# Five of seven stage changes of a one-core kernel: one semaphore in place of block exit, semaphore clearing and barrier

## The chip, the cores and the metric

The kernel runs on one core of a Trainium2 chip. The metric is the device time of one execution in microseconds, median over runs. Engines are written as the profile writes them: PE is TensorE, PEld its weight loads, DVE VectorE, ACT ScalarE, POOL GpSimd, SP SyncE; a q behind a name (POOLq) is the engine's sequencer, whose waits, branches and drains are not counted as busy time.

## The reference

A small language-model tower in float32, 64 x 128 tokens of width 128:

```python
h = tok(x, w)                                    # table lookup
h = h + attn0(layernorm(h), Wk, bk, Wq, bq, Wv, bv)          # causal, softmax over queries
h = h + ffn0(layernorm(h), Wr, br, Wgate, bgate, W1, W3, W2) # 16 experts in 4 groups, gated
h = h + attn1(layernorm(h), Wqkv, Wr, Wo, ...)   # 8 heads, relative positions
h = h + ffn1(layernorm(h), W_hash, W1, b1, W2, b2)           # 64 experts, picked by hash
```

## The kernel before, in words

`tower` calls seven functions one after the other; each is a stage. They are `layer0_attention` (lookup, attention, routing; GpSimd scatters rows to the DRAM buffer XS0), `layer0_experts` (131 blocks of 128 gathered rows, two experts a block, GpSimd gathers and scatters every block, then 20 units that repair class boundaries), `layer0_combine` (sums, norm, position scores; SyncE stores them to BD), `layer1_attention`, `layer1_project` (projection, hash routing, scatter to XS1), `layer1_experts` (32 pairs of experts, scatter to YT1) and `layer1_combine` (load, average, add, store the output). Data go from stage to stage through DRAM, so a stage may begin only when the stores of the one before it have landed. I call the places between stages joints: joint 1 lies between layer0_attention and layer0_experts, joint 6 between layer1_experts and layer1_combine, joint 7 is the end of the program.

Every stage opens a block of its own (`nc.Block()` at the head of the stage). In it each engine has a body: a straight list of instructions with waits on semaphores written by hand. The stage's `with ctx:` line (346, 1088, 1402, 1667, 2019, 2311, 2497) is also where its block ends, and there every engine runs a DRAIN and then waits until all five have reported to a common semaphore; GpSimd collects the reports and answers. Then `end_stage` follows: on line 137 GpSimd drains and clears the semaphores of the stage in ranges, and on line 139 comes a second barrier of the same kind, with one more DRAIN for each engine. After it the bodies of the next stage start.

The last instruction of GpSimd's body in a stage that scatters is a wait until its scatters have landed (`pool.wait_ge(sent[...])` or `out[r]`), SyncE's in layer0_combine is a wait for its stores. Such a last wait stands in the trace on the branch that leaves the body (COMPARE_BRANCH, recorded with the `with ctx:` line): its start is the moment when the wait was met.

Of the next stages' first work these lines matter: 1203 (GpSimd clears a tile) and 1163 (its gathers, `fetch`), 1258 (PE's first transpose in layer0_experts), 1450 (SyncE's loads of layer0_combine), 1501 (VectorE's window), 2070 and 2075 (first work of layer1_project), 2342 and 2447 (first load and first transpose of layer1_experts), 2513 (ScalarE's loads of layer1_combine).

Of the kernel before, what the change touches and what calls it, by code (L numbers as in the profile page):

```python
# [8 lines left out]
F32 = mybir.dt.float32  # L9
BF16 = mybir.dt.bfloat16  # L10
I32 = mybir.dt.int32
# [4 lines left out]
P = 128  # L16
D = 128
# [4 lines left out]
HID = 512  # L22
E0, G0, EPG0 = 16, 4, 4
# [14 lines left out]
ROW = D + 2  # L38
# [85 lines left out]
class Signals:  # L124
# [8 lines left out]
        self.of_stage += own.values()  # L133
        return own | {n: self.ctx.enter_context(self.nc.semaphore(n)) for n in dma.split()}

    def end_stage(self):
        self.nc.clear_and_free_semaphores(self.of_stage)
        self.of_stage = []
        self.nc.all_engine_barrier()


MATES = EPG0 * (EPG0 - 1) // 2
# [11 lines left out]
TABLES0 = 3  # L154
# [20 lines left out]
WORKS = BLOCKS0 + SEAMS0  # L175
# [3 lines left out]
def tower(nc, A, out, stop=None):  # L179
    ctx = ExitStack()  # L180

    sems = Signals(nc, ctx)

    def dram(name, shape, dt=F32):
        return nc.dram_tensor(name, shape, dt, kind="Internal").ap()

    XS0 = dram("XS0", (ROWS0, ROW0))
    PLAN0 = dram("PLAN0", (P, TABLES0 * 2), I32)
    YT0 = dram("YT0", (TOKENS * PICKS0, D))
    BD = dram("BD", (P, TILES + 1, HEADS * TILES))  # L190
    XN3 = dram("XN3", (TOKENS, D))
    XS1 = dram("XS1", (FILLS * FILL_X, ROW))
    YT1 = dram("YT1", (FILLS * FILL_Y, D))

    with ctx:
        def keep(name, shape, dt=F32):
            return ctx.enter_context(nc.sbuf_tensor(name, shape, dt))

        banks = ctx.enter_context(nc.psum_tensor("ps", [P, 8, 512], F32))
        ps = [banks[:, i, :] for i in range(8)]  # L200
        H = keep("H", [P, TILES, D])
        ident = keep("ident", [P, P])
        before = keep("before", [P, P], BF16)
        ones = keep("ones", [P, P], BF16)

        with ExitStack() as c0:
            def sb0(name, shape, dt=F32):
                return c0.enter_context(nc.sbuf_tensor(name, shape, dt))
            filler = sb0("filler", [P, ROW])
            plan = sb0("plan", [1, P, TABLES0, 2], I32)  # L210
            source = sb0("source", [P, WORKS], I32)
            w1 = sb0("w1", [P, E0, HID])
            w3 = sb0("w3", [P, E0, HID])
            w2 = sb0("w2", [P, E0, HID // P, D])
            layer0_attention(nc, A, sems, ps, H, ident, before, ones, filler, w1, w3, w2, plan, source, PLAN0, XS0)
            sems.end_stage()
            if stop == "A":
                return
            layer0_experts(nc, sems, ps, ident, filler, plan, source, w1, w3, w2, XS0, YT0, XS1, YT1)
            sems.end_stage()  # L220
            if stop == "C":
                return
        with ExitStack() as c1:
            wnT = c1.enter_context(nc.sbuf_tensor("wnT", [P, P, TILES], F32))
            layer0_combine(nc, A, sems, ps, H, ident, wnT, YT0, BD)
            sems.end_stage()
            if stop == "D":
                return
            readT = c1.enter_context(nc.sbuf_tensor("readT", [P, P, TILES], F32))
            layer1_attention(nc, A, sems, banks, ident, wnT, readT, BD)  # L230
            sems.end_stage()
            layer1_project(nc, A, sems, ps, H, ident, before, ones, readT, XN3, XS1)
            sems.end_stage()
            if stop == "E":
                return
        layer1_experts(nc, A, sems, ps, ident, XS1, YT1)
        sems.end_stage()
        layer1_combine(nc, sems, H, YT1, out)
        sems.end_stage()


def route_top2(dve, V, step, s, u, small, prob, rank, first, second, work, pair, picks, logit, total, row, fresh, taken,
# [92 lines left out]
    dve.wait_ge(s["r_slots"], made(u))  # L335


def layer0_attention(nc, A, sems, ps, H, ident, before, ones, filler, w1, w3, w2, plan, source, PLAN0, XS0):


    ctx = ExitStack()
# [4 lines left out]
    with ctx:  # L346
        def sb(name, shape, dt=F32):
# [84 lines left out]
        s = sems("a_const a_made a_fill a_dests a_steps a_st a_mv a_ve a_rstd a_xn a_pT a_xT a_pQ a_pK a_pV a_qT a_kT "  # L432
                 "a_pL a_max a_prob a_den a_rsum a_vs a_pR a_h a_st1 a_mv1 a_ve1 a_rstd1 a_shift1 a_xn1 a_pT1 a_x1T a_pG a_logit "
                 "r_worth r_spread r_a r_less r_exp r_b r_chosen r_fresh r_carry r_low r_high r_tags r_counted r_c r_slots t_step "
                 "t_table t_seam t_reached t_source",
                 dma="a_load a_xload a_spare a_expw a_got0 a_got1 a_got2 a_got3 a_got4 a_got5 a_got6 a_got7 "
                     "a_sent0 a_sent1 a_sent2 a_sent3 a_sent4 a_sent5 a_plan")
        got = [s[f"a_got{r}"] for r in range(8)]
        sent = [s[f"a_sent{r}"] for r in range(RING)]
        n_load = 10  # L440
        blk = ctx.enter_context(nc.Block())

        def done(n):

# [628 lines left out]
                    gates(n - 4)  # L1073


def layer0_experts(nc, sems, ps, ident, filler, plan, source, w1, w3, w2, XS0, YT0, XS1, YT1):


    ctx = ExitStack()
# [8 lines left out]
    with ctx:  # L1088
        def sb(name, shape, dt=F32):
# [14 lines left out]
        s = sems("e_pT e_xT e_w1s e_w3s e_p1 e_p3 e_gate e_g e_py e_y e_tags e_places e_clean",  # L1104
                 dma="e_rest e_x0 e_x1 e_x2 e_x3 e_filled e_out0 e_out1 e_out2 e_out3 e_had0 e_had1 e_had2 e_had3")
        landed = [s[f"e_x{r}"] for r in range(RING)]
        out = [s[f"e_out{r}"] for r in range(RING)]
        had_in = [s[f"e_had{r}"] for r in range(RING)]
        pT, py = ps[0], [ps[1], ps[6], ps[7]]
        p1, p3 = [ps[2], ps[3]], [ps[4], ps[5]]  # L1110
        blk = ctx.enter_context(nc.Block())

        def done(n):

# [278 lines left out]
                if v - 2 >= MAIN:  # L1393
                    summed(v - 2)

def layer0_combine(nc, A, sems, ps, H, ident, wnT, YT0, BD):

    ctx = ExitStack()  # L1400
    RING = 4
    with ctx:
        def sb(name, shape, dt=F32):
# [23 lines left out]
        pT, pQ, pR, pB = ps[0], ps[1], ps[2], ps[4:8]  # L1427
        COUNT = TILES // QUAD
        n_load = 6
        blk = ctx.enter_context(nc.Block())  # L1430

        def done(n):

# [35 lines left out]
        @blk.gpsimd  # L1469
        def _(pool):  # L1470
            nc.gpsimd.memset(power[:], -0.5)
            nc.gpsimd.memset(window[:], 0.0)
            nc.gpsimd.memset(headmask[:], 1.0).then_inc(s["d_const"], 1)
            pool.wait_ge(s["d_const"], 1)

            nc.gpsimd.affine_select(out=headmask[:], in_=headmask[:], compare_op=ALU.is_ge, fill=0.0, base=0,
                                    pattern=[[-DH, HEADS]], channel_multiplier=1).then_inc(s["d_const"], 1)
            pool.wait_ge(s["d_const"], 2)
            nc.gpsimd.affine_select(out=headmask[:], in_=headmask[:], compare_op=ALU.is_ge, fill=0.0, base=DH - 1,
                                    pattern=[[DH, HEADS]], channel_multiplier=-1).then_inc(s["d_const"], 1)  # L1480
            for n in range(-2, COUNT + 2):
                if 0 <= n < COUNT:
                    pool.wait_ge(s["d_ve"], done(n))
                    reuse(pool, s["d_wn"], n, 2)
                    reuse(pool, s["d_shift"], n, 2)
                    nc.gpsimd.tensor_tensor(rstd[:, n % 2].rearrange("p a j -> p (a j)"),
                                            ve[:, n % 2].rearrange("p a j -> p (a j)"), power[:],
                                            ALU.pow).then_inc(s["d_rstd"], 1)
                if 0 <= n - 2 < COUNT:
                    m = n - 2  # L1490
                    pool.wait_ge(s["d_wT"], done(m))
                    nc.gpsimd.tensor_copy(wnT[:, :, m * QUAD:(m + 1) * QUAD],
                                          wT[:, m % 2].rearrange("d i b -> d b i")).then_inc(s["d_wnT"], 1)

        @blk.vector
        def _(dve):
# [154 lines left out]
                    summed(n)  # L1651


def layer1_attention(nc, A, sems, banks, ident, wnT, readT, BD):


    ctx = ExitStack()
    OCT = 8
    PAIRS = OCT // 2
    COUNT = P // 2  # L1660
# [6 lines left out]
    with ctx:  # L1667
# [24 lines left out]
        pOT = banks[:, 4, 0:P]  # L1692
        summed = pO.rearrange("p (c x) -> p c x", c=CH)
        n_load = 4
        blk = ctx.enter_context(nc.Block())

        def done(n):

# [311 lines left out]
    dve.wait_ge(s["h_slots"], made(u))  # L2010


def layer1_project(nc, A, sems, ps, H, ident, before, ones, readT, XN3, XS1):


    ctx = ExitStack()
    RING = 6
    DEEP = 4
    with ctx:
# [37 lines left out]
        blk = ctx.enter_context(nc.Block())  # L2057

        def done(n):

# [238 lines left out]
                    hashed(n + 2)  # L2299


def layer1_experts(nc, A, sems, ps, ident, XS1, YT1):


    ctx = ExitStack()
# [5 lines left out]
    with ctx:  # L2311
# [17 lines left out]
        blk = ctx.enter_context(nc.Block())  # L2329

        def done(n):

# [157 lines left out]
                    down(2 * q)  # L2490


def layer1_combine(nc, sems, H, YT1, out):

    ctx = ExitStack()
    RING = 4
    with ctx:
# [9 lines left out]
        blk = ctx.enter_context(nc.Block())  # L2507
# [52 lines left out]
```

## Time and profile before

| what | value |
|---|---|
| median of 3 runs | 1961.01 us (1959.53 to 1961.54) |
| the profiled execution, its own time | 1958.28 us |
| its span, first to last instruction | 1956.6 us |
| PE busy | 1639.8 us, 84% |
| DVE, POOL, ACT busy | 1074.6, 963.3, 888.9 us |
| granted TensorE clock, mean | 0.905 of full |

The span is 1.7 us shorter than the execution's own time, which lies 2.7 us below the median of the runs. Busy shares are means over seven stages with different limits; at a joint nothing is busy, so the joints are to be read from the sequencers' rows and from the timeline, with their times from the span's start.

### The profile page before, as it was taken

What the parts mean: (1) busy time and instruction counts of PE and PEld (TensorE: products, weight loads), DVE (VectorE), ACT (ScalarE), POOL (GpSimd) and SP (SyncE); (2) the same over time, 40 slices, a digit from 0 to 9 for tenths busy, and PEclk for the clock granted to TensorE, in tenths of its full rate; (3) what the DMA queues carried; (4) which work ended last, traced back from release to release, by engine and by line L of the source; (5) the groups of instructions that cost most, each with busy time, mean ns of one, the idle gap of its engine ahead of it and who ended that gap; (6) DMA issues with size and microseconds to landing.
All of it is one profiled execution on the core that took longest, in us unless ns stands there. A gap on an engine that the chain in (4) does not pass through costs nothing. (4 is left out here: it accounts for less than half of the span.)

```text
span 1956.6 us, 45023 instructions
## 1 busy us (share of the span) xinstructions
PE 1639.8 (84%) x13854; PEld 1424.3 (73%) x13854; DVE 1074.6 (55%) x3456; ACT 888.9 (45%) x1800; POOL 963.3 (49%) x1000
## 2 busy tenths in 40 slices
PE   5888509999999999999999597999666349999990
PEld 3655409999999999999999264666555338888870
DVE  3688765555555555555553693888578602222224
ACT  3655304444454444444442484666444224444430
POOL 7888763333333455333337451333177725555450
PEclk9989759999999999999999698999766569999995
DMA  4333212221221222111201474333011057666638
GB/s 118 108 98 115 71 50 63 53 51 52 63 53 53 58 67 73 52 51 51 62 25 47 160 272 150 100 104 94 9 53 32 14 151 201 183 167 164 178 100 262
DMA packets 202823, 187.34 MB, mean 96 GB/s; under 512 B 26855, under 2 KB 169333, under 8 KB 200674
## 3 DMA queue, kind: packets, MB, share of 16 engines
q1 hardware_dynamic: 163872, 129.55, 23.4%
q0 software_dynamic: 30128, 46.52, 8.0%
q10 hardware_dynamic: 8594, 8.40, 1.3%
q8 instruction: 121, 1.98, 0.4%
q14 instruction: 108, 0.88, 0.1%
HBM read 114.46 MB, written 78.99 MB: 99 GB/s over the span
## 5 line engine op out<-in xcount | busy, mean ns | idle before, releaser
L1198 POOL DMA_INDIRECT YT<-e_y_t,e_place x131 | 132.9, 1015 | 382.9 <-DVE e_y_t L1368 374.8
L1270 PE MATMUL ps<-w,e_g_t 128*128 (+1 forms) x2256 | 300.6, 276 | 0.5 <-issue 0.5
L1299 ACT ACTIVATE e_gate_t<-ps 128x512 f32<-128x512 f32 x282 | 168.4, 597 | 267.3 <-PE ps L1239 264.2
L1239 PE MATMUL ps<-e_xT,e_w1s 128*128 128x128 f32 x2096 | 277.9, 276 | 0.4 <-ACT e_xT L1306 0.4
L1246 PE MATMUL ps<-e_xT,e_w3s 128*128 128x128 f32 x2096 | 277.3, 276 | 0.0
L1270 PEld LDWEIGHTS ps<-w,e_g_t 128*128 128x128 f32 x2256 | 274.3, 192 | 3.0 <-issue 1.4
L1239 PEld LDWEIGHTS ps<-e_xT,e_w1s 128*128 128x128 f32 x2096 | 256.0, 193 | 0.7 <-ACT e_xT L1306 0.7
L1246 PEld LDWEIGHTS ps<-e_xT,e_w3s 128*128 128x128 f32 x2096 | 255.7, 193 | 0.0
L2369 POOL DMA_INDIRECT YT<-i_y_t,i_place x160 | 155.4, 971 | 179.7 <-DVE i_y_t L2427 84.9
L1354 DVE TENSOR_TENSOR e_g_t<-e_gate_t,ps 128x512 f32<-128x512 f32 x282 | 193.6, 687 | 44.8 <-PE ps L1246 38.9
L2393 ACT ACTIVATE i_h_t<-ps,i_b_t 128x320 f32<-128x320 f32 x256 | 132.0, 527 | 183.4 <-PE ps L2458 181.9
L1292 ACT COPY e_w1s<-w 128x512 f32 x262 | 162.0, 618 | 78.4 <-issue 74.5
L1163 POOL DMA_INDIRECT e_x<-XS,source x131 | 145.3, 1109 | 42.9 <-issue 39.0
L1336 DVE COPY e_share<-e_x 128x1 f32 x262 | 37.6, 154 | 227.3 <-issue 227.3
L2089 POOL DMA_INDIRECT XS<-g_rows,h_slot x128 | 124.8, 975 | 69.4 <-issue 39.2
L1325 DVE COPY e_w3s<-w 128x512 f32 x262 | 112.2, 428 | 77.4 <-issue 73.6
L2458 PE MATMUL ps<-i_xT_t,i_w 128*128 128x320 f32 x512 | 153.5, 444 | 1.0 <-DVE i_xT_t L2407 1.0
L513 POOL DMA_INDIRECT XS<-rows,r_slot x128 | 127.8, 998 | 37.1 <-issue 35.6
L2469 PEld LDWEIGHTS ps<-i_w,i_h_t 128*128 128x128 f32 x1024 | 121.9, 192 | 5.0
L2469 PE MATMUL ps<-i_w,i_h_t 128*128 128x128 f32 x1024 | 124.6, 275 | 0.0
L2458 PEld LDWEIGHTS ps<-i_xT_t,i_w 128*128 128x128 f32 x512 | 93.6, 193 | 37.9 <-issue 6.7
L1736 POOL TENSOR_TENSOR f_S<-f_S,f_mx 128x512 f32<-128x512 f32 x64 | 66.7, 1043 | 108.1 <-DVE f_mx L1818 108.1
(315 smaller groups left out, 2828.0 us busy)
## 6 DMA issues: line engine op xcount, KB each, us to landing
i_w<-in_L_ffn_W SPq DMA_DIRECT2D x64, 512.0 KB
f_bd<-BD SPq DMA_DIRECT2D x128, 128.0 KB, 2.6
BD<-d_pos SPq DMA_DIRECT2D x15, 1024.0 KB, 4.9
w<-in_L_ffn_W SPq DMA_DIRECT2D x48, 256.0 KB, 3.3
XS<-filler SPq DMA_DIRECT2D x32, 325.0 KB
i_x<-XS SPq DMA_DIRECT2D x64, 130.0 KB
YT<-filler SPq DMA_DIRECT2D x32, 256.0 KB
d_got<-YT SPq DMA_DIRECT2D x16, 512.0 KB, 6.0
```

Of the source, the lines that this page charges most:

```text
L1163: nc.gpsimd.indirect_dma_start(out=x[:, n % RING, :].bitcast(I32), out_offset=None, in_=XS0.bitcast(I32), in_offset=bass.IndirectOffsetOnA ...
L1198: nc.gpsimd.indirect_dma_start(out=YT0, out_offset=bass.IndirectOffsetOnAxis(ap=place[:, n % RING:n % RING + 1], axis=0), in_=y[:, n % RIN ...
L1239: last = nc.tensor.matmul(p1[p][:, bass.ts(c, P)], of, xT[:, n % 2, :], start=True, stop=True)
L1246: last = nc.tensor.matmul(p3[p][:, bass.ts(c, P)], of, xT[:, n % 2, :], start=True, stop=True)
L1270: last = nc.tensor.matmul(py[v % 3][:, 0:D], g[:, p, c, :], w2[:, e, c, :].rearrange("p o d -> p (o d)"), start=(c == 0), stop=(c == CH - 1))
L1292: nc.scalar.copy(w1s[:, p, :], w1[:, bass.ds(e, 1), :].rearrange("p o h -> p (o h)")).then_inc(s["e_w1s"], 1)
L1299: nc.scalar.activation(gate[:, p], p1[p][:], ACT.Silu).then_inc(s["e_gate"], 1)
L1354: V.tensor_tensor(g[:, p].rearrange("p c t -> p (c t)"), gate[:, p], p3[p][:], ALU.mult).then_inc(s["e_g"], 1)
L2369: nc.gpsimd.indirect_dma_start(out=YT1, out_offset=bass.IndirectOffsetOnAxis(ap=place[:, r, t:t + 1], axis=0), in_=y[:, r, t, :], in_offse ...
L2393: nc.scalar.activation(h[:, n % 4, c, :], p1[c][:, 0:CAP1], ACT.Gelu, bias=b1[:, n, c:c + 1]).then_inc(s["i_h"], 1)
L2458: nc.tensor.matmul(p1[c][:, 0:CAP1], w1[:, q % RING, e, bass.ts(c, P)], xT[:, q % 2, e, :], start=True, stop=True).then_inc(s["i_p1"], 1)
L2469: last = nc.tensor.matmul(pY[e][:, bass.ts(t, D)], h[:, k, c, bass.ts(t, P)], w2[:, r, e, c, :], start=(c == 0), stop=(c == CH - 1))
```

## The change

The seven blocks become two: one for the three stages of layer 0, one for the four of layer 1. Where a block used to end inside a layer (joints 1, 2, 4, 5 and 6), `meet` now adds five short bodies: SyncE and GpSimd raise one semaphore directly, ScalarE, VectorE and TensorE raise it from a DRAIN, and each engine waits until it stands at 5. Joints 3 and 7 keep block end, clearing and barrier (`clear`, the old `end_stage`), and now clear the semaphores of three or four stages at a time. GpSimd's body in layer0_combine gets one more wait, for its own last copy. The early returns for `stop` go away.

```diff
+def meet(blk, met):
+    @blk.sync
+    def _(sp):
+        sp.sem_inc(met, 1)
+        sp.wait_ge(met, ENGINES)
+    @blk.gpsimd
+    def _(pool):
+        pool.sem_inc(met, 1)
+        pool.wait_ge(met, ENGINES)
+    @blk.scalar
+    def _(act):
+        act.drain().then_inc(met, 1)
+        act.wait_ge(met, ENGINES)
...
@@ tower @@
+        met = sems("met_rows met_experts")
+        with nc.Block() as blk:
...
-            layer0_attention(nc, A, sems, ps, H, ident, before, ones, filler, w1, w3, w2, plan, source, PLAN0, XS0)
-            sems.end_stage()
+                layer0_attention(nc, blk, A, sems, ps, H, ident, before, ones, filler, w1, w3, w2, plan, source, PLAN0, XS0)
+                meet(blk, met["met_rows"])
...
+                meet(blk, met["met_experts"])
...
+            layer0_combine(nc, blk, A, sems, ps, H, ident, wnT, YT0, BD)
+        sems.clear()
+        met = sems("met_attention met_project met_layer1")
+        with nc.Block() as blk:
...
+            layer1_attention(nc, blk, A, sems, banks, ident, wnT, readT, BD)
+            meet(blk, met["met_attention"])
+            layer1_project(nc, blk, A, sems, ps, H, ident, before, ones, readT, XN3, XS1)
+            meet(blk, met["met_project"])
+            c1.close()
+            layer1_experts(nc, blk, A, sems, ps, ident, XS1, YT1)
+            meet(blk, met["met_layer1"])
+            layer1_combine(nc, blk, sems, H, YT1, out)
+        sems.clear()
@@ every stage @@
-        blk = ctx.enter_context(nc.Block())
@@ layer0_combine, GpSimd's body @@
+            pool.wait_ge(s["d_wnT"], COUNT)
```

## Rows read from the trace of the kernel before

**Rows 1.** Joint 1, sequencer rows of line 346 (count, ns, first and last start in us)
```profile
L346 DVEq DRAIN  x1: 353/353/353, 277.5 to 277.5; - x1
L346 POOLq COMPARE_BRANCH  x1: 38/38/38, 286.0 to 286.0; - x1
L346 POOLq DRAIN  x1: 3989/3989/3989, 286.1 to 286.1; - x1
```

**Rows 2.** Timeline around joint 1 (start us, length us, engine, line, operation)
```profile
291.15 0.52 POOL L1203 MEMSET e_had<- 128x512 f32 x1 [6.63 <-POOLq L139]
291.95 1.01 POOL L1163 DMA_INDIRECT e_x<-XS,source  x1 [0.28 <-POOL e_had L1203]
294.51 0.48 PE L1258 MATMUL ps<-ident,e_x 128*128 128x128 f32 x1 [47.08 <-DMA e_x<-XS,source]
```

**Rows 3.** Joints 2, 5 and 6, sequencer rows of lines 1088, 2019, 2311
```profile
L1088 POOLq COMPARE_BRANCH  x1: 38/38/38, 1079.9 to 1079.9; - x1
L1088 POOLq DRAIN  x1: 4057/4057/4057, 1080.0 to 1080.0; - x1
...
L2019 POOLq COMPARE_BRANCH  x1: 33/33/33, 1575.9 to 1575.9; - x1
...
L2311 POOLq COMPARE_BRANCH  x1: 38/38/38, 1911.1 to 1911.1; - x1
L2311 POOLq DRAIN  x1: 4955/4955/4955, 1911.3 to 1911.3; - x1
```

**Rows 4.** Timeline, first instruction after joints 2, 4, 5 and 6, and PE after joint 5
```profile
1084.82 0.34 SPq L1450 DMA_DIRECT2D d_gamma<-in_L_attn_ln_gamma  x1
...
1379.78 0.10 POOL L2075 MEMSET g_eps<- 128x1 f32 x1 [6.97 <-POOLq L139]
...
1581.12 0.33 SPq L2342 DMA_DIRECT2D i_b_t<-in_L_ffn_b  x1
...
1592.21 1.11 PE L2447 MATMUL ps<-ident,i_x 128*128 128x128 f32 x4 [38.35 <-DMA i_b<-in_L_ffn_b]
...
1916.91 8.47 ACTq L2513 DMA_DIRECT2D j_got<-YT  x6
```

**Rows 5.** Joint 4, sequencer rows of line 1667
```profile
L1667 ACTq DRAIN  x1: 294/294/294, 1378.6 to 1378.6; - x1
```

**Rows 6.** Joint 3, sequencer rows of line 1402
```profile
L1402 POOLq DRAIN  x1: 1164/1164/1164, 1183.6 to 1183.6; - x1
...
L1402 SPq COMPARE_BRANCH  x1: 33/33/33, 1195.9 to 1195.9; - x1
```

**Rows 7.** All joints, sequencer rows of line 137 (clearing)
```profile
L137 POOLq DRAIN  x11: 59/76/148, 290.3 to 1956.1; - x11
L137 POOLq EVENT_SEMAPHORE_RANGE_CLEAR  x11: 45/88/332, 290.5 to 1956.2; - x11
```

**Rows 8.** Joint 1, sequencer rows of line 139 (the barrier after clearing)
```profile
L139 POOLq DRAIN  x1: 40/40/40, 290.9 to 290.9; - x1
L139 SPq EVENT_SEMAPHORE  x1: 17/17/17, 291.1 to 291.1; - x1
```

**Rows 9.** Timeline of POOL in layer0_attention
```profile
29.15 0.94 POOL L489 DMA_INDIRECT H<-in_L_tok_w,xidx  x1 [0.30 <-issue]
30.09 0.22 POOL L520 MEMSET filler<- 128x129 f32 x1
```

**Rows 10.** Windows around PE's restarts (us, busy and count of PE, PEld, DVE, ACT, POOL, then clock)
```profile
294.50:298.00 3.50, 3.13 (x13) 2.84 (x14) 0.41 (x3) 1.42 (x3) 1.91 (x2) 0.50 0.63 156
298.00:302.00 4.00, 4.00 (x38) 4.00 (x37) 2.15 (x4) 1.95 (x5) 0.00 (x0) 0.99 0.39 76
...
1595.00:1598.00 3.00, 3.00 (x7) 1.82 (x7) 0.00 (x0) 1.05 (x2) 0.00 (x0) 0.50 1.05 260
```

**Rows 11.** The page's groups (busy us, mean ns, idle before and releaser) and its instruction queue
```profile
L1198 POOL DMA_INDIRECT YT<-e_y_t,e_place x131 | 132.9, 1015 | 382.9 <-DVE e_y_t L1368 374.8
...
q8 instruction: 121, 1.98, 0.4%
```

More of the change, by code:

```diff
@@ L134, in __call__, with clear @@
         return own | {n: self.ctx.enter_context(self.nc.semaphore(n)) for n in dma.split()}
-    def end_stage(self):
+    def clear(self):
         self.nc.clear_and_free_semaphores(self.of_stage)
@@ L139, in end_stage, with _ @@
         self.nc.all_engine_barrier()
+ENGINES = 5
+def meet(blk, met):
[11 more added lines that the diff above has]
+        act.wait_ge(met, ENGINES)
+    @blk.vector
+    def _(dve):
+        dve.drain().then_inc(met, 1)
+        dve.wait_ge(met, ENGINES)
+    @blk.tensor
+    def _(pe):
+        pe.drain().then_inc(met, 1)
+        pe.wait_ge(met, ENGINES)
 MATES = EPG0 * (EPG0 - 1) // 2
@@ L204, in tower @@
         ones = keep("ones", [P, P], BF16)
[L206 to L214, printed above, removed]
-            layer0_attention(nc, A, sems, ps, H, ident, before, ones, filler, w1, w3, w2, plan, source, PLAN0, XS0)
-            sems.end_stage()
[L217 to L222, printed above, removed]
@@ L223, in tower, with sb0 @@
-        with ExitStack() as c1:
+        met = sems("met_rows met_experts")
+        with nc.Block() as blk:
+            with ExitStack() as c0:
+                def sb0(name, shape, dt=F32):
+                    return c0.enter_context(nc.sbuf_tensor(name, shape, dt))
+                filler = sb0("filler", [P, ROW])
+                plan = sb0("plan", [1, P, TABLES0, 2], I32)
+                source = sb0("source", [P, WORKS], I32)
+                w1 = sb0("w1", [P, E0, HID])
+                w3 = sb0("w3", [P, E0, HID])
+                w2 = sb0("w2", [P, E0, HID // P, D])
+                layer0_attention(nc, blk, A, sems, ps, H, ident, before, ones, filler, w1, w3, w2, plan, source, PLAN0, XS0)
+                meet(blk, met["met_rows"])
+                layer0_experts(nc, blk, sems, ps, ident, filler, plan, source, w1, w3, w2, XS0, YT0, XS1, YT1)
+                meet(blk, met["met_experts"])
+            c1 = ctx.enter_context(ExitStack())
@@ L224, in tower @@
             wnT = c1.enter_context(nc.sbuf_tensor("wnT", [P, P, TILES], F32))
[L225 to L228, printed above, removed]
+            layer0_combine(nc, blk, A, sems, ps, H, ident, wnT, YT0, BD)
+        sems.clear()
+        met = sems("met_attention met_project met_layer1")
+        with nc.Block() as blk:
             readT = c1.enter_context(nc.sbuf_tensor("readT", [P, P, TILES], F32))
-            layer1_attention(nc, A, sems, banks, ident, wnT, readT, BD)
@@ L231, in tower @@
[L231 to L239, printed above, removed]
+            layer1_attention(nc, blk, A, sems, banks, ident, wnT, readT, BD)
+            meet(blk, met["met_attention"])
+            layer1_project(nc, blk, A, sems, ps, H, ident, before, ones, readT, XN3, XS1)
@@ L335, in route_top2, with layer0_attention @@
     dve.wait_ge(s["r_slots"], made(u))
-def layer0_attention(nc, A, sems, ps, H, ident, before, ones, filler, w1, w3, w2, plan, source, PLAN0, XS0):
+def layer0_attention(nc, blk, A, sems, ps, H, ident, before, ones, filler, w1, w3, w2, plan, source, PLAN0, XS0):
     ctx = ExitStack()
@@ L1073, in _, with layer0_experts @@
                     gates(n - 4)
-def layer0_experts(nc, sems, ps, ident, filler, plan, source, w1, w3, w2, XS0, YT0, XS1, YT1):
+def layer0_experts(nc, blk, sems, ps, ident, filler, plan, source, w1, w3, w2, XS0, YT0, XS1, YT1):
     ctx = ExitStack()
@@ L1110, in layer0_experts @@
         p1, p3 = [ps[2], ps[3]], [ps[4], ps[5]]
-        blk = ctx.enter_context(nc.Block())
         def done(n):
@@ L1394, in _, with layer0_combine @@
                     summed(v - 2)
-def layer0_combine(nc, A, sems, ps, H, ident, wnT, YT0, BD):
+def layer0_combine(nc, blk, A, sems, ps, H, ident, wnT, YT0, BD):
     ctx = ExitStack()
@@ L1429, in layer0_combine @@
         n_load = 6
-        blk = ctx.enter_context(nc.Block())
         def done(n):
@@ L1651, in _, with layer1_attention @@
                     summed(n)
-def layer1_attention(nc, A, sems, banks, ident, wnT, readT, BD):
+def layer1_attention(nc, blk, A, sems, banks, ident, wnT, readT, BD):
     ctx = ExitStack()
@@ L1694, in layer1_attention @@
         n_load = 4
-        blk = ctx.enter_context(nc.Block())
         def done(n):
@@ L2010, in route_buckets, with layer1_project @@
     dve.wait_ge(s["h_slots"], made(u))
-def layer1_project(nc, A, sems, ps, H, ident, before, ones, readT, XN3, XS1):
+def layer1_project(nc, blk, A, sems, ps, H, ident, before, ones, readT, XN3, XS1):
     ctx = ExitStack()
@@ L2299, in _, with layer1_experts @@
                     hashed(n + 2)
-def layer1_experts(nc, A, sems, ps, ident, XS1, YT1):
+def layer1_experts(nc, blk, A, sems, ps, ident, XS1, YT1):
     ctx = ExitStack()
@@ L2328, in layer1_experts @@
         n_dma = 10
-        blk = ctx.enter_context(nc.Block())
         def done(n):
@@ L2490, in _, with layer1_combine @@
                     down(2 * q)
-def layer1_combine(nc, sems, H, YT1, out):
+def layer1_combine(nc, blk, sems, H, YT1, out):
     ctx = ExitStack()
@@ L2506, in layer1_combine @@
         N = TILES // QUAD
-        blk = ctx.enter_context(nc.Block())
         @blk.scalar
```

1 line of the change is left out of this document (removed).

## The prediction, made before the changed kernel was run

> **What bounds the kernel now.** I read the page first, and it shows PE busy 84% of the span, but the change touches no computation; what it touches lies between stages, where nothing computes. So the views to read are the sequencers' rows of the lines where blocks end, the timeline around the joints, and the line of the clearing. At joint 1 VectorE, the last of the other four, drains at 277.5, and they all then wait. GpSimd's last wait, for its scatters to land, is met at 286.0, and it is the last of the five [rows 1]. Its DRAIN at the block's end then takes 3.99 us, although its scatters have landed, and the first instruction of the next stage starts at 291.15 [rows 1, 2]. The reader is to see that 5.15 us pass on GpSimd with no work in them, and that nothing else covers them: the other four are waiting for GpSimd. PE resumes at 294.51, released by the gather that GpSimd issued at 291.95, after its memset at 291.15 [rows 2]. So joint 1 lies whole on the path. The same pattern stands at joints 2, 5 and 6, with DRAINs of 4.06 us at joint 2 and 4.96 us at joint 6 (joint 5 taken as 4.0) behind the landing wait [rows 3]. Joint 4 differs: GpSimd scatters nothing in that stage, and ScalarE is the last to arrive, its DRAIN ending at 1378.6 + 0.3 = 1378.9 [rows 5].
>
> **What the change removes.** From the moment the last engine is ready to the first instruction of the next stage, before:
>
> - joint 1: 291.15 - 286.0 = 5.15 us [rows 1, 2]
> - joint 2: 1084.82 - 1079.9 = 4.92 us [rows 3, 4]
> - joint 4: 1379.78 - 1378.9 = 0.88 us [rows 4, 5]
> - joint 5: 1581.12 - 1575.9 = 5.22 us [rows 3, 4]
> - joint 6: 1916.91 - 1911.1 = 5.81 us [rows 3, 4]
>
> Together 21.98 us. Each is made of the DRAIN of GpSimd (not at joint 4), a barrier, the clearing and a second barrier.
>
> **What it adds at these joints.** GpSimd leaves its body by a branch, raises the semaphore, and every engine leaves the meeting by a branch that carries the wait. From branch to next instruction the rows show 0.15 us (286.0 to 286.1, 1079.9 to 1080.0, 1911.1 to 1911.3) [rows 1, 3]. From the last drain of the second barrier at 290.9 to the release at 291.1 is 0.2 us for three semaphore steps [rows 8], so I take 0.1 for one increment that the others see. Two branches and one increment are 0.15 + 0.1 + 0.15 = 0.4 us; at joint 4, where the DRAIN of ScalarE exists already and I count from its end, one increment and one branch, rounded to 0.2. The bounds are 0.1 (an increment alone) and, if code behind the branch must be fetched, more (a rival below). Added: 4 x 0.4 + 0.2 = 1.8 us. So these five joints give 21.98 - 1.8 = 20.2 us.
>
> **What it moves.** The clearing does not go away. Eleven pairs of DRAIN and range clear stand on line 137, with medians of 76 and 88 ns and a longest of 148 and 332 ns, which is joint 1 with the most semaphores [rows 7]. Two pairs are joint 3's and one joint 7's; eight pairs belong to the five joints and now run at joints 3 and 7, where GpSimd is on the path. One long pair is 0.48 us, seven short ones 7 x 0.164 = 1.15 us, and some 0.03 us between each of the 16 instructions is 0.4 us: 2.0 us. Bounds: 1.0 if neighbouring ranges merge, 2.5 if they are cut finer. Net gain 20.2 - 2.0 = 18.2 us.
>
> **What costs nothing, and under what cover.** GpSimd's new wait in layer0_combine is for a copy that its DRAIN of 1183.6 already waited out, and SyncE's stores land only at 1195.9 [rows 6]; without that cover it would cost the end of one copy, about 1 us. GpSimd's DRAIN comes back at joint 7, behind the meeting of joint 6: there it runs from the landing at 1911.1 on while layer1_combine loads and stores until near the span's end, some 39 us, and all it would need is 5 us [rows 3]. At joint 3 GpSimd's last scatters landed 104 us before its DRAIN, which took 1.2 us [rows 3, 6]. What is queued behind the meeting wait is the whole next stage on every engine, as it was behind the barrier; no load of a later stage is moved ahead of it. SyncE and GpSimd skip their drains, but their bodies end in waits for landings, so no wait is lost that another would have to take up.
>
> **Does GpSimd start at once without its drain?** In layer0_attention a memset starts at 30.09, the instant the indirect DMA of 29.15 ends (29.15 + 0.94) [rows 9]. So an ordinary GpSimd operation does not have to pay 4 us behind an indirect DMA, and I count the DRAINs as gone, not as postponed.
>
> **The clock.** PE is granted half speed through these joints and gets full speed back some us after it resumes: at joint 1 between 294.5 and 298 the clock is 0.50, then 0.99; at joint 5 PE resumes at 1592.2 and the clock is 0.50 until about 1598 [rows 4, 10]. The delays, 3.5 and 6 us, differ by 2.5 us, and work done at half speed takes twice as long, so an earlier restart may give or cost 1.3 us at a joint that PE's work follows. For joints 1, 2 and 5 together I expect nothing, and 3 us either way.
>
> **The sum.** The profiled execution had a span of 1956.6 and took 1958.28. Less 18.2 that is a span of 1938.4 and an execution of 1940.1. It lay 2.7 us below the median of the runs, so the median to expect is 1961.0 - 18.2 = 1942.8 us. The bounds of the pieces (joints 0.1 to 0.4 us each: +1.3 us of gain; clearing: +1.0 or -0.5; clock: 3 either way) give this case its own range, 1942.8 - 5.3 = 1937.5 to 1942.8 + 3.5 = 1946.3.
>
> **Rivals.**
>
> *Upkeep comes back at joint 1.* The DRAIN may be time that GpSimd needs to settle its finished DMAs, and then its next indirect DMA would take it. Against it: the memset above, and a mean of 1.015 us over 131 scatters, nearly all of them issued after earlier ones had landed [rows 11]. If it comes back it costs only where GpSimd's first gather is the way to PE, which is joint 1; at joint 2 the first PE work waits for SyncE's loads, at joint 5 for SyncE's, and at joint 6 GpSimd has no work [rows 4]. That is one DRAIN, 4.0 us [rows 1]: 1946.8 us. Chance 0.10.
>
> *The jump costs a fetch.* At a barrier the waiting engines have the code behind it at hand; here the wait stands on a branch, and the target may not be there. Nearest rows: a packet of the instruction queue takes 0.4% x 16 x 1956.6 / 121 = 1.0 us [rows 11], and the gather of 291.95 released PE 2.6 us later [rows 2], a whole round trip. Five joints at 1.0 to 2.6 us cost 5 to 13 us, around 9: 1951.8 us. Against it: GpSimd's branches went on after 0.15 us [rows 1, 3]. Chance 0.08. The Trainium skill (Runtime: NRT & Kernel Launch, section Instruction fetch mechanics) has this as a rule: a taken branch whose target is not among the two pages held forces a fetch. By that rule the time would be this rival's if the bodies lie apart, and the forecast's if each follows the last in its engine's list; the 0.15 us of those branches agree with targets that were held.
>
> *Slower: the queue of GpSimd's DMAs is never emptied.* Before, the longest run of indirect DMAs without a DRAIN is layer0_experts, 131 gathers and 131 scatters [rows 11] and, by its loops, three times 20 more, so 322. Without joint 1's DRAIN layer0_attention's 64 lookups and 128 scatters stand before them: 514. If room runs out beyond some number above 322, each later one waits. GpSimd has 382.9 us idle before its 131 scatters, 2.9 us a block, against a busy 1.0 us for each of the two DMAs of a block [rows 2, 11]. It becomes the bound of a block only if each of the two takes 1.5 us more, and the 18.2 us are gone when the excess over that passes 0.28 us in each of the some 65 blocks left after the 322nd. At 0.35 us it gives 1942.8 + 23 = 1966 us. No row shows a limit. Chance 0.03.
>
> *No change that can be measured.* The 4 to 5 us of the DRAINs would have to be a wait for memory that the next stage's first accesses then meet instead, at all four joints, 17 us in all: 1959.8 us. Against it: each DRAIN starts only when the scatters have landed [rows 1, 3]. Chance 0.02.
>
> **How the numbers follow.** My forecast has 0.77. The measurement tells from no change what differs by over 0.2%, 3.9 us. Faster: the forecast and the first two rivals, 0.95; same 0.02; slower 0.03. The range for 8 in 10: from 1937.5, the low end of the forecast's own range, to 1949, which takes in the first rival and the cheap end of the second.
>
> **What would show it.** Right: GpSimd's rows on the five lines have no DRAIN of 4 us; from its landing wait to the first instruction of the next stage 0.4 us at joints 1, 2, 5, 6, and 0.2 at joint 4; eight more clears at the two places that keep them; stage lengths between joints as before within 1 us. Wrong: a first gather after joint 1 later than 1.3 us behind the joint, a gap over 1 us at a joint on every engine (fetch), indirect DMAs longer than 1.1 us late in layer0_experts, or stages that have grown by what the joints lost.

## The result, and the profile after

| | before | changed |
|---|---|---|
| median of the runs | 1960.8 us (1959.5 to 1961.5, 4 runs) | 1939.1 us (1938.3 to 1940.0, 4 runs) |
| profiled execution | 1958.28 us, span 1956.6 | 1940.03 us, span 1938.3 |
| mean granted TensorE clock | 0.905 | 0.907 |

The ratio of the changed kernel to the one before is 0.9893, with a 95% interval of 0.9881 to 0.9905. That is faster, inside the range of 1937.5 to 1949 us, and 3.7 us below the forecast of 1942.8. The profiled span fell by 18.3 us, where 18.2 were forecast.

First, GpSimd's rows at the meetings in the changed kernel (line 152 is the branch that ends its body, 154 its increment). They answer to [rows 1, 3].

```profile
L152 POOLq COMPARE_BRANCH  x4: 33/33/38, 286.4 to 1898.0; - x4
...
L152 POOLq COMPARE_BRANCH  x1: 33/33/33, 1075.4 to 1075.4; - x1
L152 POOLq COMPARE_BRANCH  x1: 33/33/33, 1566.8 to 1566.8; - x1
...
L154 POOLq EVENT_SEMAPHORE  x5: 17/17/17, 286.6 to 1898.2; - x5
...
L159 ACTq DRAIN  x1: 296/296/296, 1371.7 to 1371.7; - x1
```

There is no DRAIN in them. The next view is the changed kernel's timeline right behind joints 1, 2, 4, 5 and 6, which answers to [rows 2, 4].

```profile
286.77 1.28 ACT L1312 ACT_TABLE_LOAD   x1 [47.18 <-POOLq L154]
286.86 0.53 POOL L1229 MEMSET e_had<- 128x512 f32 x1 [1.91 <-POOLq L154]
...
290.21 0.48 PE L1284 MATMUL ps<-ident,e_x 128*128 128x128 f32 x1 [42.37 <-DMA e_x<-XS,source]
...
1075.70 0.34 SPq L1475 DMA_DIRECT2D d_gamma<-in_L_attn_ln_gamma  x1
...
1372.15 0.34 SPq L2094 DMA_DIRECT2D g_wo<-in_L_attn_Wo  x1
...
1567.17 0.33 SPq L2365 DMA_DIRECT2D i_b_t<-in_L_ffn_b  x1
...
1578.80 1.12 PE L2470 MATMUL ps<-ident,i_x 128*128 128x128 f32 x4 [34.01 <-DMA i_b<-in_L_ffn_b]
...
1898.38 1.00 ACTq L2535 DMA_DIRECT2D j_got<-YT  x2
```

From the last engine's arrival to the first instruction of the next stage, the rows now give 286.86 - 286.4 = 0.46, 1075.70 - 1075.4 = 0.30, 1372.15 - 1372.0 = 0.15, 1567.17 - 1566.8 = 0.37 and 1898.38 - 1898.0 = 0.38 us, together 1.7 us, where the five joints of before took 21.98. (At joint 1 I count to GpSimd's memset, as before; ScalarE's table load starts 0.09 us ahead of it.) PE follows joint 1 by 290.21 - 286.86 = 3.35 us; before it was 294.51 - 291.15 = 3.36 [rows 2]. Nothing of the DRAIN came back in the first gather.

What is left of drains and clearing: lines 238 and 257 are the ends of the two blocks, line 137 is the clearing. They answer to [rows 3, 6, 7].

```profile
L238 POOLq DRAIN  x1: 4066/4066/4066, 1177.3 to 1177.3; - x1
...
L238 SPq COMPARE_BRANCH  x1: 33/33/33, 1187.4 to 1187.4; - x1
...
L257 POOLq DRAIN  x1: 4959/4959/4959, 1898.4 to 1898.4; - x1
...
L257 SPq COMPARE_BRANCH  x1: 38/38/38, 1936.7 to 1936.7; - x1
...
L137 POOLq DRAIN  x7: 55/83/147, 1187.7 to 1937.9; - x7
L137 POOLq EVENT_SEMAPHORE_RANGE_CLEAR  x7: 45/156/350, 1187.9 to 1938.0; - x7
```

Both long DRAINs are still there, 4.07 and 4.96 us, but SyncE arrives 10 and 38 us after they start, so they cost nothing. The first of them is odd: GpSimd's last scatter landed some 100 us earlier. The clearing has 7 pairs where it had 11, with longer medians. Joint 3 runs from SyncE's arrival at 1187.4 to the first instruction at 1189.10, 1.7 us; before it was 1197.00 - 1195.9 = 1.1. Joint 7 takes 1938.3 - 1936.7 = 1.6 us, before 1956.6 - 1955.8 = 0.8. The moved clearing costs 1.4 us.

The joints and the clearing together give 21.98 - 1.7 - 1.4 = 18.9 us, against 18.3 of the span. The stages between them make up the rest. Windows over layer1_project and layer0_combine, first of before, then of the changed kernel (stretch, its length, busy and count of PE, PEld, DVE, ACT, POOL, then clock, DMA share, GB/s):

```profile
1379.78:1574.64 194.86, 106.78 (x528) 96.32 (x528) 131.90 (x560) 76.22 (x113) 125.49 (x133) 0.63 0.09 27
1084.82:1191.71 106.89, 89.42 (x350) 54.48 (x350) 84.06 (x306) 72.90 (x144) 48.72 (x37) 0.90 0.66 228
```

```profile
1372.19:1565.59 193.40, 104.78 (x528) 94.16 (x528) 133.22 (x560) 76.16 (x113) 125.50 (x133) 0.64 0.09 28
1075.70:1184.16 108.46, 91.01 (x350) 55.20 (x350) 84.19 (x306) 72.94 (x144) 47.33 (x37) 0.88 0.65 224
```

layer1_project is 1.5 us shorter at a slightly higher clock, layer0_combine 1.6 us longer at a slightly lower one, with the same instructions. (Up to SyncE's arrival at joint 3 layer0_combine is only 0.6 us longer, 111.7 against 111.1, as the wait for its stores is shorter.) The other stages moved by 0.1 to 1.0 us.

### The profile page after: what moved, and what is told of

Its sections match the earlier page's. It is cut to its first block and busy times, and to the rows that moved or that the text cites. A ratio compares the mean times of both kernels' runs of the same rounds, so it can differ in the third digit from the quotient of the medians.

```text
span 1938.3 us, 44956 instructions
## 1 busy us (share of the span) xinstructions
PE 1641.0 (85%) x13854; PEld 1423.1 (73%) x13854; DVE 1075.3 (55%) x3456; ACT 889.6 (46%) x1800; POOL 963.2 (50%) x1000
## 5 line engine op out<-in xcount | busy, mean ns | idle before, releaser
L1224 POOL DMA_INDIRECT YT<-e_y_t,e_place x131 | 132.8, 1014 | 382.1 <-DVE e_y_t L1394 382.1
```

The lines of the kernel that those rows point to most:

```text
L1224: nc.gpsimd.indirect_dma_start(out=YT0, out_offset=bass.IndirectOffsetOnAxis(ap=place[:, n % RING:n % RING + 1], axis=0), in_=y[:, n % RIN ...
```

## The experiments

**The changed kernel again**, unaltered, with a profile of its own.

> The changed kernel once more, unaltered, beside the kernel before, for a second pair of traces. The joints' rows account for 19.0 us (20.4 at joints 1, 2, 4, 5, 6 less 1.4 of clearing moved to joints 3 and 7), the medians differ by 21.7. Theory A (the rest, 2.7 us, is scatter of the stages' lengths between executions): the difference of the medians falls between 18 and 22, and stage lengths move by up to 1.5 us with no stage shorter in both executions. Theory B (a stage gained something of its own): the same stage, layer1_project (1.4 us shorter in the first trace), is again over 1 us shorter.

Measured: 1938.8 us (1938.1 to 1940.5, 4 runs) against 1960.15 for before, ratio 0.9891, interval 0.9874 to 0.9907. The profiled execution took 1940.45 us. The result repeats: the medians differ by 21.3 us. But layer1_project is again 1.4 us shorter than in before, 193.43 us against 194.86, so what theory B said of it came, and theory A's "no stage shorter in both" fell. That it gained something of its own does not follow from this; the runs below return to it.

**One part undone: GpSimd's DRAIN back in the meeting.**

```diff
@@ meet, GpSimd's body @@
-        pool.sem_inc(met, 1)
+        pool.drain().then_inc(met, 1)
```

> The changed kernel, with GpSimd's increment in the meeting put on a DRAIN again. Theory A (the four DRAINs of 4 to 5 us on GpSimd are the bulk of the gain): 17.0 us slower than the changed kernel, at joints 1, 2, 5 and 6 alone, some 1956 us, and the DRAINs at joints 3 and 7 fall from 4.1 and 5.0 us to about 1 us and below. Theory B (the DRAIN is a by-product of the block's end and clearing): under 3 us slower.

Measured: 1955.8 us (1953.9 to 1956.7, 10 runs), ratio 0.9975, interval 0.9966 to 0.9985, span 1954.6. The sequencer's row of the DRAIN in this kernel:

```profile
L154 POOLq DRAIN  x5: 1149/3985/4956, 286.3 to 1909.6; - x5
```

One by one they took 3.98, 4.05, 1.15 (joint 4, hidden), 3.98 and 4.96 us. The four that count sum to 16.97, and the median rose by 16.95 us over the changed kernel's. The profiled span rose by 16.3, as stages moved too, by up to 2.1 us (layer1_project, 195.5 us against 193.4). So the DRAIN is 17 of the 19 us, and no stage covers it. The DRAINs at joints 3 and 7, 4.07 and 4.96 us in the changed kernel, fell to 0.05 us each, as theory A has it: no indirect DMA stands between them and the DRAIN before.

**One part alone: before's seven blocks, without GpSimd's drain at their ends.** This asks whether the first DRAIN of the clearing, on line 137, would inherit the 4 us.

```diff
@@ every stage of the kernel before @@
-        blk = ctx.enter_context(nc.Block())
+        blk = ctx.enter_context(nc.Block(no_gpsimd_drain=True))
```

> The kernel before with its seven blocks, clearing and barriers, only that the blocks end without GpSimd's DRAIN. Theory A (the time is upkeep that the first DRAIN after indirect DMAs has to pay, whichever it is): the DRAIN ahead of the clearing on line 137 takes the 4 to 5 us instead, and the kernel stays within 1 us of the kernel before. Theory B (it is a wait for something that passes, or belongs to the block's end): 17 us faster, 1943 us.

Measured: 1943.3 us (1942.4 to 1944.5), ratio 0.9914, interval 0.9897 to 0.9931, span 1942.4. The clearing's rows:

```profile
L137 POOLq DRAIN  x11: 55/65/149, 287.6 to 1941.9; - x11
L137 POOLq EVENT_SEMAPHORE_RANGE_CLEAR  x11: 45/88/332, 287.8 to 1942.0; - x11
```

Theory A fell: the clearing's own DRAINs, now the first behind 128 to 322 indirect DMAs, take 0.15 us and less. A kernel that changes one argument per block has 16.9 us of the gain by the medians, and its joints' rows add up to 5.0 us where they were 21.98. Its profiled span fell by 14.2 only, with stages nearly 3 us longer in sum.

**The other part alone: clearing only at joints 3 and 7**, with before's blocks and their drains.

```diff
@@ tower, behind each of the stages of joints 1, 2, 4, 5 and 6 @@
-            sems.end_stage()
```

> The kernel before with its seven blocks and their DRAINs, but the clearing and the second barrier only at joints 3 and 7, as in the changed kernel. From the rows of before, clearing and second barrier take 0.86, 0.57, 0.76, 0.92 and 0.53 us at joints 1, 2, 4, 5 and 6, 3.6 us together; 1.4 of it comes back at joints 3 and 7. Theory A (parts add up): 2.2 us faster than before, with all four long DRAINs in place. Theory B (the clearing is what costs): over 10 us faster.

Measured: 1954.6 us (1953.4 to 1957.9, 10 runs), ratio 0.9976, interval 0.9966 to 0.9985, span 1952.7. The span is 3.9 us shorter and the median 5.6, where the joints' rows account for 1.9. Of the other 2.0 us of the span, layer1_project gives all:

```profile
1378.16:1570.97 192.81, 104.23 (x528) 93.58 (x528) 131.55 (x560) 76.25 (x113) 125.33 (x133) 0.65 0.09 28
```

It took 192.8 us at a clock of 0.65, before 194.9 at 0.63. Over four kernels the length and the clock of this stage go together: 195.5 at 0.60 (DRAIN back), 194.9 at 0.63, 193.4 at 0.64 (changed), 192.8 at 0.65. Nothing in the stage's code differs between them; only its start does. Whether the clock makes the length was not tried by itself.

**Before again, and the changed kernel a third time**, one profiled execution each.

> The kernel before, unaltered, for a second trace of it. The first trace of before comes from an execution of 1958.28 us, 1.9 below the median of 19 runs. Theory A (the 2.3 us between the joints' 19.0 and the medians' 21.3 are that trace's short stages): a span of about 1958.5 us here, joints as in the first trace within 0.2 us each, and 2 us more in the stages. Theory B (the joints give more than their rows show): the span is 1956 to 1957 again, with the median still near 1960.

> The changed kernel a third time, for the same comparison: joints within 0.1 us of the first two traces of it, stages within 1.5 us, layer1_project at 193.4 us if its 1.4 us are the changed kernel's own, anywhere from 193 to 195.5 if they go with the time that it spends at half clock.

Measured: 1958.40 us with a span of 1956.7, and 1939.26 us with a span of 1937.6. The stages repeat within 0.3 us for before and within 0.8 us for the changed kernel. The span of before is theory B's, not the 1958.5 of theory A, but B's reason did not come: its five joints add up to 22.1 us, where the first trace has 21.98. layer1_project took 194.9 us in both traces of before, and 193.4, 193.4 and 193.3 in the three of the changed kernel, so its length is no scatter between executions; it belongs to each kernel. So the profiled executions are 1958.28 and 1958.40 against 1940.03, 1940.45 and 1939.26: a difference of 18.4 us. The medians of the runs taken side by side differ by 21.3 and 21.7. (Before's own median was between 1959.2 and 1960.8 us from one set of runs to the next.) Before's runs lie 0.8 to 2.7 us above its profiled executions, the changed kernel's 0.9 and 1.6 below. There is no trace of the other executions, so where these 3 us are stays open.

**What does the DRAIN pay for? Drains set at chosen counts of indirect DMAs.**

```diff
@@ changed kernel, layer0_experts, GpSimd: scatter(n) @@
+                if n in (2, 16, 17, 18, 26, 58):
+                    pool.drain()
@@ layer0_combine, GpSimd, last @@
+            pool.drain()
+            pool.drain()
```

> The changed kernel with extra DRAINs on GpSimd: six in layer0_experts, each behind the wait for a block's result, when its DMAs have landed, with 200, 28, 2, 2, 16 and 64 indirect DMAs since the DRAIN before, and two in a row at the end of layer0_combine. Theory A (a fixed price for the first DRAIN after any indirect DMA): all six take about 4 us, the second of the pair 0.05. Theory B (a price for each DMA since the last DRAIN, up to some length): about 0.1 us for 2 DMAs, 4 us only for 200. The total grows by up to 2 us for each 4-us DRAIN.

Measured: 1944.7 us, span 1943.0. Three of the drains in layer0_experts (line 1225), and the pair that stands 102 us behind the last scatter:

```profile
L1225 POOLq DRAIN  x1: 4642/4642/4642, 313.8 to 313.8; - x1
...
L1225 POOLq DRAIN  x1: 1344/1344/1344, 449.0 to 449.0; - x1
...
L1225 POOLq DRAIN  x1: 5264/5264/5264, 624.7 to 624.7; - x1
...
L1522 POOLq DRAIN  x1: 4039/4039/4039, 1182.2 to 1182.2; - x1
...
L1523 POOLq DRAIN  x1: 46/46/46, 1186.3 to 1186.3; - x1
```

A fixed price is refuted: 16 indirect DMAs since the last DRAIN cost 1.34 us, 28 cost 2.33 and 64 cost 5.26, which is 0.084, 0.083 and 0.082 us each, and a second DRAIN behind the first costs 0.05. The two drains behind 2 DMAs took 1.81 and 2.91 us, but they began with a gather in flight and ended 0.1 us after its semaphore stood full (399.86 and 406.76 us), so they also waited. Time alone doesn't pay the debt: 4.04 us were still due after 102 us of no DMA.

**The same behind waits for the DMAs issued last.**

```diff
@@ changed kernel, layer0_experts, GpSimd: scatter(n) @@
+                if n in (10, 11, 15, 31, 79, 119):
+                    pool.wait_ge(landed[(n + 3) % RING], 16 * ((n + 3) // RING + 1))
+                    pool.wait_ge(out[(n - 1) % RING], 16 * ((n - 1) // RING + 1))
+                    pool.drain()
```

> The changed kernel with six explicit drains on GpSimd in layer0_experts, each behind waits for the gather and the scatter issued last, so that nothing of its DMAs is in flight; since the last drain there are then about 208, 2, 8, 32, 96 and 80 indirect DMAs. Theory A (the price is what was issued since the last drain, about 0.082 us for each indirect DMA, with an upper end): about 0.2 us for 2, 0.7 for 8, 2.6 for 32, and 4 to 5.3 for 80, 96 and 208. Theory B (a price of 1.3 to 2 us falls on each drain whatever the number, as the two drains behind 2 DMAs took 1.8 and 2.9 us): 1.3 us or more for 2 and for 8 as well.

Measured: 1956.2 us, span 1954.4. The six drains, in order of time:

```profile
L1227 POOLq DRAIN  x1: 5944/5944/5944, 356.7 to 356.7; - x1
...
L1227 POOLq DRAIN  x1: 206/206/206, 367.3 to 367.3; - x1
...
L1227 POOLq DRAIN  x1: 691/691/691, 387.8 to 387.8; - x1
...
L1227 POOLq DRAIN  x1: 2651/2651/2651, 475.6 to 475.6; - x1
...
L1227 POOLq DRAIN  x1: 9102/9102/9102, 739.7 to 739.7; - x1
...
L1227 POOLq DRAIN  x1: 6979/6979/6979, 967.9 to 967.9; - x1
```

By the trace, 216, 2, 8, 32, 111 and 85 indirect DMAs stand between one drain and the next (I had expected 96 and 80 for the last two; the extra lookups at the stage's seams were left out of my count, and one of them was still in flight when the fifth drain began; it landed 2 us later, 7 us before that drain's end). For the last five this is 0.103, 0.086, 0.083, 0.082 and 0.082 us each, and the drain at the block's end, with 60, took 4.94, again 0.082. Theory A's price holds and theory B fell, but A's upper end of 5.3 us fell too: 111 DMAs cost 9.1 us. The long runs don't follow the line: 216 cost 5.9 us, and elsewhere 192 cost 3.99, 322 cost 4.06, 128 cost 3.98, 160 cost 4.96, 514 cost 4.07. Some of their debt must have been settled on the way. One thing can be read off. Behind 192, 200 and 216 DMAs counted from the program's start (joint 1 of before, and the first added drain of each of these two kernels) a drain took 3.99, 4.64 and 5.94 us, which is 0.082 and 0.081 us for each further DMA: the price holds here as well, and only some 49 of the 192 are due (an estimate, 3.99 / 0.082). What settles the others, no row shows; that is open.

**The meeting itself against a block's barrier.** Both light parts are put into before: seven blocks without GpSimd's drain, and clearing at joints 3 and 7 only. (The diff is that of the two kernels above together.)

> The kernel before with its seven blocks kept, each opened without GpSimd's drain at its end, and the stages' semaphores cleared only behind layer0_combine and layer1_combine, as in the changed kernel. What is left of the change is then only the meeting: at five joints the block's own barrier and its jump stand where the changed kernel has one semaphore. Theory A (the gain is the GpSimd drain plus the clearing, and a block's barrier costs about what the semaphore does): the joints shrink by 16.9 (what blocks without the drain gave in the span) and by about 1.9 to 2.2 (what the joint rows gave for fewer clearings); the span is 1937.5 to 1939.5 and the ratio to before 0.988 to 0.991, the same as the changed kernel within 1 us. Theory B (the barrier with its SyncE drain and jump costs 0.3 us or more a joint over the semaphore): the span is 1.5 us or more above the changed kernel's, 1940 to 1941.

Measured: 1939.4 us (1938.9 to 1942.7, 4 runs), ratio 0.9901, interval 0.9884 to 0.9917, span 1937.2. Theory A: it is the changed kernel's time within the interval. (The 16.9 of the expectation are from the medians; the span gave 14.2.) Its row of the block's end at joint 1 (line 341), and the timeline behind it:

```profile
L341 POOLq COMPARE_BRANCH  x1: 38/38/38, 286.7 to 286.7; - x1
```

```profile
287.07 1.28 ACT L1281 ACT_TABLE_LOAD   x1 [47.23 <-PEq L341]
287.08 0.53 POOL L1198 MEMSET e_had<- 128x512 f32 x1 [1.86 <-POOLq L341]
```

From GpSimd's branch at 286.7 to the memset are 0.38 us; with the semaphore it was 0.46. From the last arrival to the next stage's first instruction the five joints take 1.7 us in this kernel and 1.7 in the changed one. So two blocks instead of seven, and the hand-made meeting, bring nothing of their own that these runs can show.

**Work taken ahead of the joints.** With the drains gone, what follows a joint is the wait for the next stage's loads. In this kernel six constants of layer0_combine are loaded in layer0_experts, the first four pairs' weights of layer1_experts in layer1_project, the tile that is cleared at joint 1 is cleared in layer0_attention, and the finished stages' semaphores are cleared on GpSimd inside layer0_combine and layer1_combine.

```diff
@@ changed kernel, layer1_project, SyncE, first @@
+            sp.dma_start(load["i"][2][:], A["L1_ffn_b1"]).then_inc(load["i_b1"], 16)
+            for q in range(4):
+                load_pair(sp, A, load, q)
@@ layer0_experts, SyncE @@
+            for dst, src in zip(load["d"], (... six of layer0_combine's constants ...)):
+                sp.dma_start(dst[:], src).then_inc(load["d_load"], 16)
@@ layer0_combine, GpSimd, behind its masks @@
+            nc.clear_and_free_semaphores(gone)
@@ tower, GpSimd's body behind the meeting of joint 6 @@
+                nc.clear_and_free_semaphores(gone)
```

> The changed kernel with work that needs nothing from the stage before moved ahead of its joint, into tiles of its own: the six small loads of layer0_combine into layer0_experts, b1 and the weights and biases of the first four pairs of layer1_experts into layer1_project, the clearing of a tile at joint 1 into layer0_attention; and the semaphores of finished stages cleared while GpSimd has room in layer0_combine and layer1_combine. From rows: joint 1 0.8 us (memset 0.52 and its wait), joint 2 2.7 us (six loads issued ahead of the first big one), joint 5 up to 8 us (PE starts 11 us after the joint, and without the weights 2.6 to 4 us after it), joints 3 and 7 0.7 us each. Theory A (all of it lies on the path, as the drains did): 8 to 13 us faster than the changed kernel, 1926 to 1931 us. Theory B (transfers at joint 5 are bound by the memory, and the scatters and loads only move): under 4 us.

Measured: 1930.9 us (1929.4 to 1932.6, 5 runs), ratio 0.9852, interval 0.9839 to 0.9866, span 1928.0. It is the fastest here, 8 us below the changed kernel. At joint 5 of this kernel:

```profile
1563.99 0.38 SPq L2401 DMA_DIRECT2D i_x<-XS  x1
...
1568.68 0.69 PE L2492 MATMUL ps<-ident,i_x 128*128 128x128 f32 x2 [27.09 <-DMA i_x<-XS]
```

PE resumes 4.7 us after the joint, and in the changed kernel it was 1578.80 - 1567.17 = 11.6: 7 us of the gain. layer0_combine, to SyncE's arrival, is 3.4 us shorter (joint 2's loads), and joints 3 and 7 together 1.3. Joint 1 gave nothing, where 0.8 was expected: from GpSimd's branch its first gather starts after 1.1 us (1.3 in the changed kernel), and PE's first matmul after 4.4 us (3.8). Why is open. Theory A holds, at its low end. In the same trace the clearing has moved into layer0_combine (line 1521), and the block's end (line 247) reads:

```profile
L247 POOLq DRAIN  x1: 48/48/48, 1174.8 to 1174.8; - x1
...
L1521 POOLq DRAIN  x3: 71/141/318, 1077.7 to 1078.6; - x3
```

The DRAIN of 4 us is gone, behind the same 514 indirect DMAs as the 4066 ns of line 238. That was not expected, and led to the last kernel.

**A clearing ahead of the DRAIN.** The kernel with the DRAIN back, plus one spare semaphore that is cleared ahead of it.

```diff
@@ meet, GpSimd's body, against the kernel with the DRAIN back @@
+    spare = nc.alloc_semaphore(met.name + "_spare")
...
+        nc.clear_and_free_semaphores([spare])
         pool.drain().then_inc(met, 1)
```

> The changed kernel with a DRAIN of GpSimd ahead of its increment at each meeting (as in the run that took 1955.76 us), and ahead of that DRAIN the clearing of one spare semaphore on GpSimd, which is a short DRAIN and a range clear. In the run with work ahead of the joints the clearing stood before the DRAIN of the block's end, and that DRAIN took 48 ns behind 514 indirect DMAs, where the changed kernel's took 4066 ns. Theory A (the clearing settles what the long DRAIN pays for, at its own 0.1 to 0.3 us): the five DRAINs of the joints take under 0.1 us each, and the time is that of the changed kernel plus about 0.3 us at each of the four joints behind GpSimd's landing, 1940 to 1941. Theory B (the long DRAIN is paid whatever stands before it, and its absence there had to do with the moved loads): 3.98, 4.05, 3.98 and 4.96 us again, and 1956 to 1958 us.

Measured: 1939.3 us (1938.4 to 1939.6, 4 runs), ratio 0.9895, interval 0.9878 to 0.9911, span 1937.7. Line 155 is the clearing, 156 the DRAIN that took 3.98 to 4.96 us without it:

```profile
L155 POOLq DRAIN  x5: 46/53/1158, 287.2 to 1897.3; - x5
L155 POOLq EVENT_SEMAPHORE_RANGE_CLEAR  x5: 37/44/47, 287.3 to 1897.4; - x5
...
L156 POOLq DRAIN  x5: 40/40/46, 287.4 to 1897.5; - x5
```

Theory A: all five are 46 ns or less, and the 17 us are gone although both kinds of DRAIN are executed. (The 1158 ns are joint 4's, where no indirect DMA stands before it; the long kind took 1149 there.) So the long DRAIN was not a wait for GpSimd's own work, which the short one waits out as well, nor for its DMAs, which had landed. It pays for something that the short DRAIN and range clear ahead of it make unnecessary. Which of the two does it was not tried.

## Why the prediction was right, step by step

- **What the change removes**, 21.98 us: right. Adding the DRAIN alone back costs 16.95 us, and the clearing with its second barrier at five joints is most of the rest. "Together 21.98 us. Each is made of the DRAIN of GpSimd, a barrier, the clearing and a second barrier" left open which part carries it; the parts run one by one say 17 us for the DRAIN, 1.9 us for the clearing net of what it costs at joints 3 and 7, and nothing for the barrier.
- **What it adds**, 1.8 us: measured 1.7. The increment and the two branches cost 0.30 to 0.46 us a joint; at joint 4 one increment and one branch cost 0.15.
- **What it moves**, 2.0 us: measured 1.4. The term was oversized because the eight moved pairs merged into four (7 in place of 11), with one of 0.35 us; its low bound was 1.0.
- **What costs nothing**: right in the price, wrong in one of its rows. At joint 3 GpSimd's DRAIN was put at 1.2 us as before, because its scatters had landed 104 us earlier; it took 4.07. The cover held all the same: SyncE arrives 10 us after the DRAIN starts. At joint 7 4.96 us lie under 38 us, as foreseen.
- **Does GpSimd start at once**: right. The memset follows the joint and the gather the memset as before, and PE starts 3.35 us after the memset. The rival that the upkeep returns at joint 1 was worth 4 us there and got none.
- **The jump costs a fetch**: it doesn't. From GpSimd's branch at 286.4 to its increment at 286.6 are 0.2 us, and all five joints stay at 0.46 us or less. By the rule of the Trainium skill (Runtime: NRT & Kernel Launch, section Instruction fetch mechanics) that is what targets among the held pages look like; 1.0 to 2.6 us a joint are in no row.
- **The queue that is never emptied**: no limit was met with 514 indirect DMAs in a run. The scatters' group, which answers to [rows 11]:

```profile
L1224 POOL DMA_INDIRECT YT<-e_y_t,e_place x131 | 132.8, 1014 | 382.1 <-DVE e_y_t L1394 382.1
```

  The mean is 1014 ns where it was 1015, and the idle time ahead of them 382.1 us where it was 382.9. The reader may note that something does add up along such a run, 0.082 us a DMA up to the 111 that were counted out; in these kernels it fell due at a DRAIN only.
- **No change that can be measured**: refuted at every joint that had a long DRAIN; it was not a wait for memory that the next accesses then met.
- **The clock**, 0 with 3 us either way: right as a bound. The stages together are 0.6 us longer, and in the two stages read above the length goes with the clock; that the clock is the cause was not tried. "Stage lengths between joints as before within 1 us" missed for one of seven, layer1_project with 1.4 us less; layer1_attention lies at the limit with 1.0 more, and the rest is within 0.9.
- **The sum**: for the profiled execution 1940.1 was forecast and 1940.03 measured. The step that was off is the last one, "the median to expect is 1961.0 - 18.2": it took over before's 2.7 us between profiled execution and median. In the changed kernel that distance is -0.9 and -1.6 us, and this makes the 3.7 us by which the median lies below the forecast. Why is open.

The agreement of 18.2 with 18.3 in the span is partly luck: 0.1 us too much added, 0.6 too much moved, and 0.6 lost in the stages. That the median still fell inside the range, 3.7 us below the forecast, has a part that nobody foresaw, the distance between profiled execution and median.

## What to carry to other kernels

Look at the DRAIN of each engine at the end of a block separately; here one engine's DRAIN was 17 of the 19 us, and one argument, or one cleared semaphore ahead of it, removes it as well as the rewrite did. In these kernels every body of a stage that scatters ends in waits for its DMAs, and what GpSimd's DRAIN guarded beyond them showed nowhere, in results or in time; where such a wait is missing, nothing here says that the DRAIN may go. Once a joint costs 0.4 us, the next gain is behind it: of the 11.6 us from joint 5 to PE's first matmul, loads issued a stage earlier took 7.

## What the runs showed of the chip

- GpSimd's DRAIN at a block's end, or written out, costs 0.082 us for each indirect DMA since the last one (8 to 111 of them: 0.69 to 9.10 us), after all have landed and even 100 us later. Longer runs, of 128 to 514, cost 4.0 to 5.9 us: part of them has been settled on the way, and behind that point each further DMA costs 0.082 us again (192, 200 and 216 DMAs: 3.99, 4.64 and 5.94 us).
- The price is not a property of every DRAIN. At the joints the DRAINs of the clearing took 0.05 to 0.15 us behind the same DMAs, and behind one clearing the long kind took 0.04 us. The Trainium skill (VectorE: DVE Perf Modes, section The DRAIN you can't avoid) gives about 12 ns, constant, for the DRAINs of the runtime's preamble and postamble on all engines. The DRAINs at the joints are the kernel's own: SyncE's took 7 ns there, GpSimd's 4 to 5 us at the ends of blocks, so a DRAIN has to be read on its own engine and line.
- A barrier of five engines and a meeting on one semaphore cost the same: 0.38 and 0.46 us from the last arrival to GpSimd's next instruction at joint 1, 1.7 us in either kernel over five joints.
- One stage with identical instructions took 192.8 to 195.5 us in four kernels that differ only ahead of it, and its mean granted clock ran from 0.65 to 0.60 with it. A change of 1 to 2 us in a joint can't be read from the total alone in this kernel.
